# Graph attention on one core: blocks transposed wholly by TensorE or wholly by VectorE, instead of every block by both

**Trace summary.** The page is one execution under the profiler, slowest core; times in us unless marked ns, Lnnn a source line. Parts: engine busy times, 40 slices in busy tenths (PEclk is TensorE's granted clock), DMA queues, the critical chain, the costliest instruction groups (busy, mean ns, idle before and its releaser), DMA issues.

```text
span 658.1 us, 8913 instructions
## 1 busy us (share of the span) xinstructions
PE 631.8 (96%) x2581; PEld 382.4 (58%) x2581; DVE 604.5 (92%) x1520; ACT 530.0 (81%) x422; POOL 301.2 (46%) x334
## 2 busy tenths in 40 slices
PE   4399999999999999999999999999999999999998
PEld 3355555665566555665556655666556665556554
DVE  4699999999999999899999999999999999988982
ACT  4588989679996799878997699967899679987871
POOL 0067634655265551755436653465426555120340
PEclk9589999999999999999999999999999999999999
DMA  8999979998698995998969886999859999871101
GB/s 270 295 304 293 288 267 310 284 295 282 175 314 233 297 289 179 265 281 211 309 236 288 252 261 180 283 269 267 283 147 289 268 307 302 260 230 41 64 1 64
DMA packets 166273, 160.13 MB, mean 243 GB/s; under 512 B 17232, under 2 KB 115664, under 8 KB 165328
## 3 DMA queue, kind: packets, MB, share of 16 engines
q1 hardware_dynamic: 166224, 159.56, 82.2%
HBM read 151.06 MB, written 8.45 MB: 242 GB/s over the span
## 4 chain that ended last, share of the span: by engine, by line
PE 88%; DVE 8%; SPq 3%; issue 1%; DMA 0%; DVEq 0%
PE yT_ps L422 63%; PE at_ps L413 21%; DVE block L338 4%; PE side_ps L428 3%; SPq L178 2%; DVE sq_t L347 2%; DVE out_sb L365 1%; DVE f_new L359 1%; PE at_ps L428 0%; DMA adj_sq<-in_adj_dram 0%; DVE part_max L338 0%; DVE z_inv L352 0%; SPq L172 0%; SPq L185 0%; SPq L204 0%
## 5 line engine op out<-in xcount | busy, mean ns | idle before, releaser
L422 PE MATMUL yT_ps<-block,xn 128*128 128x512 f32 x1024 | 503.7, 595 | 0.0
L313 ACT ACTIVATE block<-block,neg_max 128x2048 f32<-128x2048 f32 x128 | 256.6, 2005 | 105.3 <-DVE neg_max L389 105.1
L413 PEld LDWEIGHTS at_ps<-ident,adj_pe 128*128 128x128 f32 x1280 | 211.1, 202 | 178.9 <-issue 154.5
L286 ACT ACTIVATE block<-f_all,f_new 128x2048 f32<-128x2048 f32 x128 | 254.8, 1991 | 1.0 <-DVE f_new L372 1.0
L264 POOL TENSOR_TENSOR xn<-x_in,z_inv 128x128 f32<-128x128 f32 x128 | 106.0, 828 | 306.3 <-DVE z_inv L352 299.0
L338 DVE CUSTOM_DVE_ANT_0 block<-at_ps,block 128x512 f32<-128x512 f32 (+1 forms) x384 | 213.7, 599 | 21.9 <-PE at_ps L413 20.7
L413 PE MATMUL at_ps<-ident,adj_pe 128*128 128x128 f32 x1280 | 214.6, 284 | 12.7 <-DVE part_max L338 10.5
L347 DVE STREAM_TRANSPOSE sq_t<-adj_sq 128x768 f32<-128x768 f32 x128 | 210.3, 1643 | 6.5 <-DMA adj_sq<-in_adj_dram 6.5
L422 PEld LDWEIGHTS yT_ps<-block,xn 128*128 128x128 f32 x1024 | 169.8, 195 | 66.1 <-issue 63.6
L338 DVE CUSTOM_DVE_ANT_0 block<-sq_t,block 128x768 f32<-128x768 f32 x128 | 145.5, 1137 | 0.0
L242 POOL TENSOR_TENSOR products<-x_in,wa_rows 128x512 f32<-128x512 f32 x56 | 72.5, 1294 | 5.9 <-DMA x_in<-in_x_dram 5.9
(11 more groups left out here) (23 smaller groups left out, 44.3 us busy)
## 6 DMA issues: line engine op xcount, KB each, us to landing
adj_pe<-in_adj_dram SPq DMA_DIRECT2D x32, 2560.0 KB, 11.4
adj_sq<-in_adj_dram SPq DMA_DIRECT2D x768, 64.0 KB, 5.1
x_in<-in_x_dram SPq DMA_DIRECT2D x8, 1024.0 KB, 5.5
f_all<-f_dram SPq DMA_DIRECT2D x7, 1024.0 KB, 4.9
out_dram<-out_sb SPq DMA_DIRECT2D x7, 1024.0 KB, 5.6
bias_sb<-in_L_gnn_bias_dram SPq DMA_DIRECT2D x1, 1024.0 KB, 5.6
out_dram<-out_sb SPq DMA_DIRECT2D x4, 256.0 KB, 2.1
f_dram<-f_new SPq DMA_DIRECT2D x7, 8.0 KB, 5.4
```

The costliest lines, as they stand in the source:

```text
L286: act.activation(block[:, k % BLOCK_BUFS, :], f1_all[:, b % 2, :], ACT.Prelu, bias=f_new[:, b % 2, 1, n:n + 1], scale=1.0, alpha=SLOPE).th ...
L313: act.activation(E, E, ACT.Exp, bias=neg_max[:, k % 4:k % 4 + 1], scale=1.0, accum_out=z_sum[:, k % 4:k % 4 + 1]).then_inc(exp_done, 1)
L413: last = pe.transpose(at_ps[:, c, r * P:(r + 1) * P], tile[:, m], ident[:])
L422: pe.matmul(yT_ps[:, c, :], xn[:, k % (LAG + 1), :], block[:, k % BLOCK_BUFS, cols(c)], start=(n == 0), stop=(n == BLOCKS - 1)).then_inc(m ...
```

**Starting point.**

| what | before |
|---|---|
| time, median of 3 (us) | 659.27 |
| profiled execution: its time / its span (us) | 659.89 / 658.1 |
| TensorE matmul busy | 631.8 us, 96% |
| VectorE busy | 604.5 us, 92% |
| ScalarE busy | 530.0 us, 81% |
| GpSimd busy | 301.2 us, 46% |
| chain that ended last | PE 88%, DVE 8%, SyncE's queue 3% |
| TensorE transposes of `adj` | 1280, 128x128 |
| VectorE transposes | 128 of 768 columns, mean 1643 ns |
| ScalarE, logits / exponential of a block | 1991 / 2005 ns |
| ScalarE, copy of 512 columns of `yT_ps` | mean 579 ns |
| VectorE, residual of 512 columns | mean 679 ns |
| DMA | 160.13 MB, 166273 packets, 82.2% of 16 engines |

**Computes.**

```python
# x: 8 x 2048 x 128, adj: 8 x 2048 x 2048, W: 128 x 128, a1, a2: 128 x 1, bias: 2048 x 128, all float32
h = jnp.einsum('bnf,fo->bno', input, W)
f1 = h @ a1
f2 = h @ a2
e = f1 + jnp.swapaxes(f2, 1, 2)
e = jnp.where(e >= 0, e, ALPHA * e)            # ALPHA = 0.2
attention = jax.nn.softmax(adj * e, axis=1)    # over the rows of adj
h_prime = jnp.einsum('bij,bjo->bio', attention, h) + bias[None, :, :]
return h_prime + input
```

**Change tried.** Of the 16 blocks of a batch, 4 are now of kind A (the first 512 columns) and 12 of kind B (the other 1536). An A block is transposed wholly by TensorE: 16 tiles in four chunks, over three PSUM banks that rotate. A B block is transposed wholly by VectorE, in two halves of 1024 columns, from squares whose 32 columns lie side by side. In a batch the A blocks stand at turns 0, 4, 8, 12 (0, 1, 8, 12 in the first batch). An A unit serves two blocks, is 2 MB and is read in rows of 256 elements (1 KB); a B unit serves four, is 4 MB and is read in rows of 128 elements (512 bytes), as four quadrant loads of 1 MB, two issued by SyncE and two by ScalarE. Each kind has two buffers. x, bias and output move in rows of 512 bytes, a quarter in one DMA and the rest in twelve. f1 of the next batch is transposed by TensorE, copied by ScalarE and stored and spread by DMAs that ScalarE issues. GpSimd folds its products once more, so that VectorE sums 16 columns a row where it summed 32.

```diff
-UNIT_BUFS = 3
+A_BUFS = 2
+B_BUFS = 2
...
-SQ_LOAD = 4
+AT_BANKS = 3
...
-    SQ_LOADS = QUADS * SQUARES // SQ_LOAD
-    PARTS = PE_CHUNKS + 1
+    A_BLOCKS = BLOCKS // 4
+    B_BLOCKS = BLOCKS - A_BLOCKS
+    A_COLUMNS = A_BLOCKS * P
+    A_CHUNKS = A_COLUMNS // CHUNK
+    B_CHUNKS = CHUNKS - A_CHUNKS
+    A_PER_UNIT = 2
+    A_WIDTH = A_PER_UNIT * P
+    B_PER_UNIT = PER_CHUNK
+    A_UNITS = A_BLOCKS // A_PER_UNIT
+    B_UNITS = B_BLOCKS // B_PER_UNIT
+    ALL_A_UNITS = B * A_UNITS
+    ALL_B_UNITS = B * B_UNITS
...
+    def slots_of(b):
+        a, other = iter(range(A_BLOCKS)), iter(range(A_BLOCKS, BLOCKS))
+        turns = [0, 1, 8, 12] if b == 0 else [0, 4, 8, 12]
+        return [next(a) if n in turns else next(other) for n in range(BLOCKS)]
+    ORDER = [(b, slot) for b in range(B) for slot in slots_of(b)]
+    IS_A = [slot < A_BLOCKS for b, slot in ORDER]
+    BEFORE = [sum(1 for k in range(j) if IS_A[k] == IS_A[j]) for j in range(TOTAL)]
+    PARTS = [A_PARTS if is_a else B_PARTS for is_a in IS_A]
+    PARTS_BEFORE = [sum(PARTS[:k]) for k in range(TOTAL + 1)]
+    A_AT = [k for k in range(TOTAL) if IS_A[k]]
 
 
     O_STEPS = [3, 4, 5, 6]
...
     RESIDUAL_STEPS = [step + 2 for step in O_STEPS]
-    DOT_STEPS = [2, 3, 4, 5, 6, 7, 8, 9]
-    SUM_STEPS = [6, 10]
-    ADD_STEPS = [10, 11, 12, 13]
-    FOLDED = F // 4
-    adj_by_tile = adj.rearrange("b (t p) (s c) -> b s p t c", p=P, c=CHUNK)
-    adj_by_square = adj.rearrange("b (c r) (s q j) -> b s q r c j", r=SQ, q=QUADS, j=P)
...
-    f1_dram = nc.dram_tensor("f1_dram", [UNITS, CHUNK], F32).ap()
+    DOT_STEPS = [3, 4, 5, 6, 7, 8, 9, 10]
+    SUM_STEPS = [7, 11]
+    ROWS_STEP = 8
+    STORE_F1_STEP = 9
+    SPREAD_F1_STEP = 11
+    STORE_OUT_STEP = 8
+    ADD_STEPS = [12, 13, 14, 15]
+    FOLDED = F // 8
+    FOLDS = 3
+    adj_a_cols = adj[:, :, 0:A_COLUMNS].rearrange("b (t p) (u c) -> b u p t c", p=P, c=A_WIDTH)
+    adj_b_cols = adj[:, :, A_COLUMNS:].rearrange("b (c r) (u q j) -> b u q r c j", r=SQ, q=QUADS, j=P)
...
-        adj_pe = sb("adj_pe", [P, UNIT_BUFS, PE_TILES, CHUNK])
-        adj_sq = sb("adj_sq", [P, UNIT_BUFS, SQUARES, P])
-        sq_t = sb("sq_t", [P, SQ_ROWS])
+        adj_a = sb("adj_a", [P, A_BUFS, BLOCKS, A_WIDTH])
+        adj_b = sb("adj_b", [P, B_BUFS, N // SQ, P])
+        sq_t = sb("sq_t", [P, B_PARTS, HALF])
...
+        def by_slot(chunk, c):
+            if c < A_CHUNKS:
+                return chunk
+            return chunk.rearrange("p (q m a) -> p m q a", q=QUADS, a=SQ)
+        def of_slots(chunk, c):
+            if c < A_CHUNKS:
+                return chunk
+            return chunk.rearrange("p (m q a) -> p m q a", q=QUADS, a=SQ)
+        def a_rows(t):
+            return t[0:A_COLUMNS].rearrange("(r p) f -> p r f", p=P)
+        def b_rows(t, c, q):
+            first = c * CHUNK + q * P
+            return t[first:first + P].rearrange("(m a) f -> a m f", a=SQ)
+        def load_quadrants(eng, u, quads):
+            slot = u % B_BUFS
+            wait(eng, sq_made, B_PARTS * B_PER_UNIT * (u - B_BUFS + 1))
+            for q in quads:
+                eng.dma_start(adj_b[quad(q), slot], adj_b_cols[u // B_UNITS, u % B_UNITS, q]
+                              ).then_inc(b_landed[slot], 16)
+        def load_x_b(eng, b):
+            for c in range(A_CHUNKS, CHUNKS):
+                for q in range(QUADS):
+                    eng.dma_start(x_in[quad(q), b % 2, rows_of(c), :], b_rows(x[b], c, q)
+                                  ).then_inc(x_landed[b % 2], 16)
...
         @code.sync
         def _(sp):
-            def load_unit(u):
-                b, s, slot = u // UNITS, u % UNITS, u % UNIT_BUFS
-                consumed = PER_UNIT * (u - UNIT_BUFS + 1)
-                wait(sp, at_made, PE_CHUNKS * consumed)
-                sp.dma_start(adj_pe[:, slot], adj_by_tile[b, s, :, 0:PE_TILES]).then_inc(pe_landed[slot], 16)
-                wait(sp, sq_made, consumed)
-                for c in range(0, SQUARES, SQ_LOAD):
-                    for q in (0, 2, 1, 3):
-                        some = slice(PE_ROWS // SQ + c, PE_ROWS // SQ + c + SQ_LOAD)
-                        sp.dma_start(adj_sq[quad(q), slot, c:c + SQ_LOAD], adj_by_square[b, s, q, :, some]
-                                     ).then_inc(sq_landed[slot], 16)
-            def load_x(b):
...
+                sp.dma_start(x_in[:, b % 2, 0:A_BLOCKS, :], a_rows(x[b])).then_inc(x_landed[b % 2], 16)
 
             def store_out(b):
                 sp.wait_ge(o_drained, CHUNKS * (b + 1))
-                sp.dma_start(out_rows[b], by_unit(out_sb[:])).then_inc(out_stored, 16)
+                sp.dma_start(a_rows(out[b]), out_sb[:, 0:A_BLOCKS, :]).then_inc(out_stored, 16)
+                for c in range(A_CHUNKS, CHUNKS):
+                    for q in range(QUADS):
+                        sp.dma_start(b_rows(out[b], c, q), out_sb[quad(q), rows_of(c), :]).then_inc(out_stored, 16)
...
-                    spread_f1(b)
-                load_unit(u)
-                if u == 1:
-                    load_x(1)
-                if u == 2:
-                    sp.dma_start(by_unit(bias_sb[:]), bias_rows).then_inc(bias_landed, 16)
-                if s == 0 and b >= 2:
-                    store_out(b - 2)
-            store_out(B - 2)
+            load_x_a(0)
+            load_a(0)
+            load_quadrants(sp, 0, (0, 1))
+            load_a(1)
+            load_quadrants(sp, 1, (0, 1))
+            load_x_a(1)
+            load_x_b(sp, 1)
+            sp.dma_start(bias_sb[:, 0:A_BLOCKS, :], a_rows(bias)).then_inc(bias_landed, 16)
+            for c in range(A_CHUNKS, CHUNKS):
+                for q in range(QUADS):
+                    sp.dma_start(bias_sb[quad(q), rows_of(c), :], b_rows(bias, c, q)).then_inc(bias_landed, 16)
+            for k in range(TOTAL):
+                b, n = k // BLOCKS, k % BLOCKS
+                if n == 0 and 0 < b < B - 1:
+                    load_x_a(b + 1)
+                    load_x_b(sp, b + 1)
+                if n == STORE_OUT_STEP and b > 0:
+                    store_out(b - 1)
+                if IS_A[k] and BEFORE[k] % A_PER_UNIT == A_PER_UNIT - 1:
+                    u = BEFORE[k] // A_PER_UNIT + A_BUFS
+                    if u < ALL_A_UNITS:
+                        load_a(u)
+                if not IS_A[k] and BEFORE[k] % B_PER_UNIT == B_PER_UNIT - 1:
+                    u = BEFORE[k] // B_PER_UNIT + B_BUFS
+                    if u < ALL_B_UNITS:
+                        load_quadrants(sp, u, (0, 1))
             for c in range(CHUNKS):
                 sp.wait_ge(o_drained, CHUNKS * (B - 1) + c + 1)
-                sp.dma_start(out_rows[B - 1, :, c], out_sb[:, rows_of(c)].rearrange("p m f -> p (m f)")
-                             ).then_inc(out_stored, 16)
-            sp.wait_ge(out_stored, 16 * (B - 1 + CHUNKS))
...
                 pool.tensor_tensor(terms[:, :, 0:F // 2], terms[:, :, 0:F // 2], terms[:, :, F // 2:], ALU.add
                                    ).then_inc(multiplied, 1)
                 pool.wait_ge(multiplied, before + 2)
+                pool.tensor_tensor(terms[:, :, 0:F // 4], terms[:, :, 0:F // 4], terms[:, :, F // 4:F // 2], ALU.add
+                                   ).then_inc(multiplied, 1)
+                pool.wait_ge(multiplied, before + 3)
                 wait(pool, sums_done, 2 * (b - 1) + kind)
                 pool.tensor_tensor(folded[:, rows_of(part), :], terms[:, :, 0:FOLDED],
...
+                pool.tensor_tensor(terms[:, :, 0:F // 4], terms[:, :, 0:F // 4], terms[:, :, F // 4:F // 2], ALU.add
+                                   ).then_inc(multiplied, 1)
+                pool.wait_ge(multiplied, before + 3)
...
+            def store_f1(b):
+                act.wait_ge(rows_made, b)
+                act.copy(f_rows[:], side_ps[0:BLOCKS, 0:P]).then_inc(rows_copied, 1)
+                act.wait_ge(rows_copied, b)
+                act.dma_start(f1_dram[0:A_COLUMNS].rearrange("(r p) -> r p", p=P), f_rows[0:A_BLOCKS, :]
+                              ).then_inc(f1_stored, 16)
+                for c in range(A_CHUNKS, CHUNKS):
+                    act.dma_start(f1_dram[cols(c)].rearrange("(q m a) -> m q a", q=QUADS, a=SQ),
+                                  f_rows[rows_of(c), :].rearrange("m (q a) -> m q a", a=SQ)).then_inc(f1_stored, 16)
+            def spread_f1(b):
+                act.wait_ge(f1_stored, 16 * (1 + B_CHUNKS) * b)
+                wait(act, leaky_done, BLOCKS * (b - 1))
+                act.dma_start(f1_all[:, b % 2, :].rearrange("p (o i) -> p o i", o=1),
+                              f1_dram.rearrange("(o i) -> o i", o=1).partition_broadcast(P)).then_inc(f1_spread, 16)
+            load_x_b(act, 0)
             act.wait_ge(wT_made, 1)
-            act.copy(wT[:], side_ps[:, 0:P]).then_inc(wT_copied, 1)
+            act.copy(wT, side_ps[:, 0:P]).then_inc(wT_copied, 1)
             for kind in range(2):
                 act.wait_ge(wa_made, kind + 1)
```

(145 more changed lines are left out.)

77 lines of the change are left out of this document (30 added, 47 removed).

**Estimate beforehand.** The prediction took DMA as the closest limit: 75 us a batch, 633 us in all, plus a few microseconds of coupling gave 638 us, range 612 to 700. VectorE's 72 us a batch alone gave 609 us, plus some 8 us.

**After the run.** New time over old: 1.222, so slower.

The changed kernel takes 806.06 us (median of four runs, 802.92 to 808.18) against 659.46 us: 1.222 times as long, 95% interval 1.217 to 1.227. The profiled execution took 804.48 us, its span is 802.7 us.

What follows compares the result with a forecast made beforehand.

Steps and rivals of the forecast that it cites:

- ScalarE's DMA issues: ScalarE, per batch: about 5 us of issues, beside 64 us of activations and 2 us of copies, 71 us.
- few microseconds of coupling: Whole kernel: a few microseconds added to the 633 us from DMA, giving the forecast 638 us.
- the 75 us of the DMA engines: DMA per batch, closest limit: 59 us for 14.7 MB, 13 us for 1 KB rows, 3 us for the f1 broadcast.
- TensorE sets the pace before: TensorE in the kernel before: busy end to end in steady state, one batch taking 78.2 us.
- leaves TensorE at about 67 us a batch: TensorE: 64 transposes a batch instead of 160, at 0.117 us each, remove 11.3 us.
- the step from the count to a gain: With 11.3 us a batch off TensorE, the pace passes to others: VectorE 72 us, ScalarE 71 us, DMA 75 us.
- VectorE at 72 us a batch: VectorE: four blocks at about 2.7 us, twelve at 4.8 us, plus 3.5 us of residuals and sums.
- Contiguous squares transpose in about half the time a column: VectorE's B blocks: 2048 contiguous columns at half of 2.07 ns each, 2.2 us, so 4.8 us a block.
- a small risk: VectorE: contiguous squares transpose no faster, a batch 96 us, the kernel about 805 us; chance one in twenty.
- The rival that was named: DMA: 512-byte rows get only 217 GB/s, a batch 84 us, kernel about 700 us; no separate chance, slower overall 0.42.

**Why the prediction was wrong.**

Forecast were 638 us and a faster kernel; measured are 806.06 us, 22% slower. The main cause: the change takes no work from VectorE (busy 604.5 us before, 605.9 after), and makes it wait 143 us longer. It waits 87.3 us for ScalarE where it waited 2.2, mainly because ScalarE is held 29 us a batch while it issues DMAs; and 77.3 us for TensorE's transposes of the A blocks where it waited 20.7. With the same bytes on the same queues in rows of 2 KB, which cut the hold at two issues from 7.5 to 0.9 us, the kernel took 760.60 us; with the A transposes moved ahead of the matmuls 778.87 us; with both 737.59 us. So 68 of the 147 us are shown by edits; for the rest there are only the waits. Two steps of the prediction failed: ScalarE's DMA issues, put at about 5 us a batch, and the "few microseconds of coupling" on top of the longest sum of one resource, the 75 us of the DMA engines.

- TensorE sets the pace before, and the change takes 96 of its 160 transposes a batch away: right as a count. That this leaves TensorE at about 67 us a batch was not met: it was busy 74.7 us (314.3 of the 400 us from 200 to 600, in a batch of 95.1), as it now pauses and its granted clock in that stretch was 0.89 where it was 1.00. And the step from the count to a gain was weak: VectorE stood just behind TensorE. By the busy time of the windows VectorE needed 75.1 us of a 78.2 us batch before (busy 384.1 of the 400 us from 200 to 600), and 74.8 us of the 95.1 us after (busy 314.6 of the same 400). The prediction put VectorE at 72 us a batch, from steps that it has alone; beside GpSimd they are longer. The multiply of 1024 columns steps in 1.2 us alone and took 2.28 us beside GpSimd's product (1309 ns in the mean, 24 of them a batch, so some 2.6 us by estimate). At 74.8 us a batch the whole change could bring no more than 27 us.
- Contiguous squares transpose in about half the time a column: right. 1024 columns take 1218 ns, 1.19 ns a column, where 768 strided ones took 1643 ns, 2.14 a column; a B block took 4.79 us where 4.8 was forecast. The Trainium skill, SBUF — State Buffer, section "Door 1: The DMA port swizzle", says that an SBUF line is 16 bytes and that each access that crosses to a new line pays a penalty. Columns that lie four float32 apart are on a new line each time, and the trace agrees, 2.14 against 1.19 ns. The prediction named a small risk, 805 us if contiguous squares transposed no faster; the time came out near it by luck, as that risk did not come true.
- ScalarE needs about 5 us a batch for DMA issues: this is the term that failed worst. It was taken as short issues; measured are 0.27 + 1.02 us for the stores of f1, 7.5, 7.4 and 6.0 us for three pairs of quadrants and 6.9 us for the spread, 29.2 us. Activations that stood ahead of the issue still ran during it, so the loss is smaller than the hold: ScalarE stands idle behind its issues for 93 us in all (20 us of them in the first 45 us), and for 4 us with 2 KB rows. The Trainium skill, DMA: Bandwidth & Descriptors, section "Issuing engines are not separate DMA queues", says that issuing from several engines only saves the sequencer time of starting a DMA, "which is usually small relative to the DMA itself". The trace does not agree for rows of 512 bytes: a pair of issues took 7.5 us, and one 1 MB load 18.2 us to land; for rows of 2 KB it does, 0.87 and 17.3 us.
- DMA is the closest limit, at 75 us a batch with 250 GB/s from large loads on two queues: the rate was nearly right, 268 GB/s between 20 and 60 us, but DMA did not set the pace. The rival that was named, 700 us if 512-byte rows got only 217 GB/s, was not the reason either. The mean of the whole run is 199 GB/s, and yet neither VectorE nor TensorE waits for a load of `adj`, while SyncE waited 225.6 us for VectorE to free a buffer of squares. With 2 KB rows the rate between 20 and 60 us was the same, 264 GB/s, and the kernel 45 us faster.
- A few microseconds of coupling: wrong by an order. VectorE waits 9.7 us a batch (77.3 / 8) for TensorE. The transposes of an A block stand behind matmuls that wait for an exponential and for GpSimd, and the last of its four chunks behind matmuls of the next step. Moving them ahead took 41 us off that wait and 27 us off the kernel. Part of the wait may be the clock's: after a pause of 6.88 us it was granted at 0.50, and the ten matmuls ahead of an A block took 6.4 us where they step in 4.3 us at the full clock.
- What was not foreseen at all: moving the issues away from ScalarE brings less than the hold costs. With the quadrants on SyncE the kernel took 778.02 us, 28 us less, and with f1 there too 809.15 us, since one queue in order makes x and f1 late: GpSimd then waited 102.8 and 95.9 us for x, and ScalarE 34.4 us for f1 in the second case. On one queue the squares came at 222 GB/s.

What stays open: VectorE's idle time with 2 KB rows and the transposes moved ahead, 132 us against 54 us before. 44 us of it are waits for ScalarE; that they come from short A blocks (four steps of 0.61 us) before ScalarE's two activations of 2.0 us was not tried. Nor was it tried what the lowered clock of TensorE costs.

**What to carry to other kernels.**

Before work is moved off the engine that sets the pace, read how far behind it the next one stands in the same batch: here 75.1 us against 78.2 us, so that 11 us less on TensorE could be worth 3. A DMA issue is not free on an engine that also computes: count its rows and those of the loads ahead of it in the queue, read the issue's own duration from the timeline, and give an engine in the critical loop only loads of few rows, behind work that does not need it soon. And blocks of two kinds with the same mean do not cost the mean when each engine looks only one or two blocks ahead: look at what each kind makes its neighbour wait for.

**What the runs showed of the hardware.**

- The issue of a DMA took the longer, the more rows the loads in the queue had. Two loads of 1 MB in 512-byte rows held ScalarE 7.5 us, in 2 KB rows 0.87 us, at rates of 268 and 264 GB/s (20 to 60 us) and with median times to landing of 18.2 and 17.3 us. The broadcast of f1 behind them, the same DMA in both runs, took 6.94 and 0.35 us. With more loads in the queue, at the start, a pair in 2 KB rows took 4.68 us.
- For loads of 1 MB into 32 partitions the row size alone did not change the rate: 222 GB/s in 512-byte rows and 228 in 2 KB rows on one queue; two queues brought 268 and 264 (each between 20 and 60 us).
- After TensorE had stood for 6.88 us its granted clock was 0.50 (1.2 GHz) from 333.84 to 338.00 us; four matmuls of 128x512 then stepped in 0.89 us each, where a step is 0.43 us at the full clock (2.4 GHz).
- VectorE's multiply of two SBUF operands (1024 columns, 1.2 us) took 2.28 us while GpSimd multiplied 512 columns, and GpSimd's next instruction took 1.59 us where it takes 0.73; both in one timeline (of the changed kernel):

```profile
257.07 1.26 POOL L301 TENSOR_TENSOR products<-x_in,wa_rows 128x512 f32<-128x512 f32 x1
257.14 2.28 DVE L430 CUSTOM_DVE_ANT_0 block<-sq_t,block 128x1024 f32<-128x1024 f32 x1
...
258.41 1.59 POOL L305 TENSOR_TENSOR products<-products 128x256 f32<-128x256 f32 x1
```
